# Decoder kernel on eight cores: loads issued one group behind another

### What is the reference?

```python
x = x + window_attention(layernorm(x))                      # 16 heads, window 64
x = x + cross_attention(layernorm(x), ctx_1024, mask)       # 8 heads of 64, 77 keys
x = x + routed_ffn(layernorm(x), w1, w2, w3, sw1, sw2, sw3) # 8 experts, top 2, and a shared one
x = x + delta_rule(layernorm(x), W_qkv, conv_w, W_z, W_out) # 16 value heads of 64, causal conv of 4 taps
x = x + cross_attention(ctx_1024, layernorm(x))             # 16 heads, with biases
x = x + quantised_ffn(layernorm(x), expert_w1, expert_w2)   # weights cut to -1, 0, 1 times a scale
```

### What does the change do?

SyncE issues the first loads as before, then each further group only when the semaphore of the group before it says that it has landed. The delta stage's two large loads become six, each with its own semaphore, and every consumer waits for the part it reads. The routed stage's load becomes two: what its first matmuls read, and the rest, for which the third expert matmul waits. The round trip of the bias pieces now stands behind the second half of the taps, and ahead of the last three groups.

```diff
--- before.py
+++ after.py
@@ -145,6 +145,10 @@
         self.loads[name] = (sem, pairs)
         return sem, 16 * len(pairs)
 
+    def wait(self, engine, name):
+        sem, pairs = self.loads[name]
+        engine.wait_ge(sem, 16 * len(pairs))
+
     def issue(self, queue, names):
         for name in names.split():
             sem, pairs = self.loads[name]
@@ -582,7 +586,8 @@
     parts = [T.early(f"routed_{n}", [3, E * 128], BF16) for n in ("b2_parts", "b3_parts")]
     weights = T.mem.load("routed_in", [
         (T.iota8[:, :], A["iota8"]), (gate[:, :], A["L0_ffn_gateT"]), (b1[:, :], A["L0_ffn_b1T"]),
-        *((w[:, :, :], A[f"L0_ffn_{n}"]) for w, n in ((w1, "w1T"), (w2, "w2T"), (w3, "w3T"), (sw1, "sw1T"), (sw2, "sw2T"), (sw3, "sw3T")))])
+        *((w[:, :, :], A[f"L0_ffn_{n}"]) for w, n in ((sw1, "sw1T"), (sw2, "sw2T"), (w1, "w1T")))])
+    later = T.mem.load("routed_later_in", [(w[:, :, :], A[f"L0_ffn_{n}"]) for w, n in ((w3, "w3T"), (w2, "w2T"), (sw3, "sw3T"))])
     of = lambda buf, h: buf[:, 4 * h:4 * h + 4, :]
     T.bias_parts = parts
 
@@ -630,6 +635,7 @@
             def step(b):
                 if h == 0:
                     pe.wait_ge(*T.bias_placed)
+                    pe.wait_ge(*later)
                     pe.wait_ge(*st.done("scalar", "xsT.1", b))
                 else:
                     pe.wait_ge(*st.done("vector", "x3.0", b))
@@ -817,11 +823,12 @@
         *((D_.tap_rows[8 * k:8 * k + 8, :], conv[k:k + 1, 0:1024].rearrange("o (c p) -> (o c) p", c=8)) for k in range(4)),
         (D_.after[:, :], A["after"]), (D_.upto[:, :], A["upto"]), (D_.causal[:, :], A["causal"]),
         (D_.nw[0:64, :], A["L1_attn_norm_weight"]), (D_.nw[64:128, :], A["L1_attn_norm_weight"])])
-    D_.taps_in = T.mem.load("delta_taps_in", [
-        *((D_.raw[k][:, :], A["L1_attn_WqkvT"][:, 1024 + 512 * k:1536 + 512 * k]) for k in range(2)),
-        *((D_.wv[:, k, :], conv[k:k + 1, 1024:2048].to_broadcast([128, 1024])) for k in range(4))])
-    D_.weights_in = T.mem.load("delta_in", [(D_.wqk[:, :], A["L1_attn_WqkvT"][:, 0:1024]), (D_.wz[:, :], A["L1_attn_WzT"]),
-                                            (D_.wout[:, :, :], A["L1_attn_WoutT"])])
+    D_.raw_in = T.mem.load("delta_raw_in", [(D_.raw[k][:, :], A["L1_attn_WqkvT"][:, 1024 + 512 * k:1536 + 512 * k]) for k in range(2)])
+    D_.taps_in = [T.mem.load(f"delta_taps_in{m}", [(D_.wv[:, k, :], conv[k:k + 1, 1024:2048].to_broadcast([128, 1024])) for k in (2 * m, 2 * m + 1)])
+                  for m in range(2)]
+    D_.wz_in = T.mem.load("delta_wz_in", [(D_.wz[:, :], A["L1_attn_WzT"])])
+    D_.wqk_in = T.mem.load("delta_wqk_in", [(D_.wqk[:, :], A["L1_attn_WqkvT"][:, 0:1024])])
+    D_.wout_in = T.mem.load("delta_wout_in", [(D_.wout[:, :, :], A["L1_attn_WoutT"])])
 
 
 class Holder:
@@ -868,7 +875,7 @@
 
         def z_ps(h):
             def step(b):
-                pe.wait_ge(*D_.weights_in)
+                pe.wait_ge(*D_.wz_in)
                 pe.wait_ge(*st.done("scalar", f"silu_v.{h}", b))
                 nc.tensor.matmul(bank(T, b, 0), D_.xT[:, b, 3:131], D_.wz[:, 512 * h:512 * h + 512], start=True, stop=True).then_inc(st.tensor[b], 1)
             return step
@@ -1222,7 +1229,7 @@
         def project(k):
             def step():
                 if k == 0:
-                    pe.wait_ge(*D_.weights_in)
+                    pe.wait_ge(*D_.wqk_in)
                     pe.wait_ge(*st.done("scalar", "taps"))
                     for b in range(B):
                         pe.wait_ge(*delta.done("scalar", "xT", b))
@@ -1644,7 +1651,7 @@
 
         def scale_out():
             act.wait_ge(*D_.small_in)
-            act.wait_ge(*D_.weights_in)
+            act.wait_ge(*D_.wout_in)
             nc.scalar.activation(D_.wout[:, :, :], D_.wout[:, :, :], ACT.Copy, scale=D_.nw[:, 0:1]).then_inc(st.scalar[0], 1)
         return {"sign.0": sign(0), "sign.1": sign(1), "decay_exp": decay_exp, "scale_out": scale_out}
 
@@ -1727,7 +1734,10 @@
 
         def taps(k):
             def step():
-                pool.wait_ge(*D_.taps_in)
+                if k == 0:
+                    pool.wait_ge(*D_.raw_in)
+                if k % 2 == 0:
+                    pool.wait_ge(*D_.taps_in[k // 2])
                 for c in range(2):
                     columns = slice(512 * c, 512 * c + 512)
                     mm = nc.gpsimd.tensor_tensor(D_.wv[:, k, columns], D_.wv[:, k, columns], D_.raw[c][:, :], ALU.mult)
@@ -1790,8 +1800,15 @@
 
         @block.sync
         def _(sp):
-            mem.issue(nc.sync, "x_in0 x_in1 x_in2 x_in3 consts_in quant_in0 context_in quant_in1 bias_in delta_small_in routed_in delta_taps_in delta_in quantised_in")
+            mem.issue(nc.sync, "x_in0 x_in1 x_in2 x_in3 consts_in quant_in0")
+            for behind, names in (("quant_in0", "context_in"), ("context_in", "quant_in1 bias_in delta_small_in"), ("quant_in1", "routed_in"), ("routed_in", "routed_later_in"),
+                                  ("routed_later_in", "delta_raw_in"), ("delta_raw_in", "delta_taps_in0"), ("delta_taps_in0", "delta_taps_in1")):
+                mem.wait(sp, behind)
+                mem.issue(nc.sync, names)
             prep["sync"]()
+            for behind, names in (("delta_taps_in1", "delta_wz_in"), ("delta_wz_in", "delta_wqk_in"), ("delta_wqk_in", "delta_wout_in quantised_in")):
+                mem.wait(sp, behind)
+                mem.issue(nc.sync, names)
             sp.wait_ge(*T.stages["conv"].done("tensor", "project.7"))
             mem.issue(nc.sync, "biased_in")
             for b in range(B):
```

### What does the profiler show before the change?

One profiled execution on the slowest core, in us unless ns is written; L12 is line 12 of the kernel. 1 busy time (PEld: TensorE's weight loads), 2 busy tenths in 40 slices (PEclk: granted clock), 3 DMA queues, 4 the chain that ended last, 5 costly groups with the idle time before them and its releaser, 6 DMA issues.

```text
span 395.8 us, 7191 instructions; the slowest of 8 cores (384.6 to 395.8 us)
## 1 busy us (share of the span) xinstructions
PE 330.1 (83%) x2829; PEld 249.8 (63%) x2829; DVE 286.6 (72%) x702; ACT 165.8 (42%) x357; POOL 115.9 (29%) x108
## 2 busy tenths in 40 slices
PE   3989387999999999990468137999999999999994
PEld 3436274788988754350124037997756996779994
DVE  4597738686765767669999999869491369974385
ACT  2198332476534316850425033131435534673340
POOL 2000026535873420698004100025020165004210
PEclk9988869799999999995659655555999999999999
DMA  6859930000000000000000000000000000000000
GB/s 181 253 155 199 190 124 3 2 2 2 1 2 2 0 0 2 0 0 0 20 19 2 1 2 2 2 0 2 0 2 2 3 2 0 2 2 2 2 1 28
DMA packets 11117, 12.00 MB, mean 30 GB/s; under 512 B 3350, under 2 KB 8774, under 8 KB 11084
## 3 DMA queue, kind: packets, MB, share of 16 engines
q1 hardware_dynamic: 10364, 11.22, 11.2%
q10 hardware_dynamic: 720, 0.33, 0.3%
HBM read 11.27 MB, written 0.27 MB: 29 GB/s over the span
## 4 chain that ended last, share of the span: by engine, by line
PE 36%; DVE 15%; ACT 1%; issue 1%; POOL 0%; DVEq 0%; ACTq 0%
PE ps L959 5%; PE ps L1532 4%; PE ps L865 4%; PE ps L1541 4%; DVE all_lanes L1105 3%; PE ps L942 3%; PE ps L934 3%; PE ps L951 2%; PE ps L976 2%; DVE delta_qk L1264 2%; DVE delta_prod L1301 2%; DVE delta_nb L1335 2%; DVE delta_x L1286 2%; DVE delta_x L1311 2%; PE ps L924 2%; PE ps L1405 1%
## 5 line engine op out<-in xcount | busy, mean ns | idle before, releaser
L196 POOL TENSOR_TENSOR rstd<-spread,minus_half 128x1 f32<-128x1 f32 x24 | 13.3, 559 | 111.2 <-DVE spread L189 111.2
L1080 POOL TENSOR_TENSOR delta_norm<-delta_norm,minus_half 128x8 f32<-128x8 f32 x8 | 13.6, 1696 | 86.4 <-DVE delta_norm L1132 86.4
L865 PE MATMUL ps<-delta_wv,delta_xT 128*128 128x512 f32 x64 | 29.4, 608 | 0.0
L1105 DVE TENSOR_TENSOR all_lanes<-ps,all_lanes 128x512 f32<-128x512 f32 x32 | 20.1, 683 | 6.6 <-POOL all_lanes L1073 6.5
L1073 POOL TENSOR_TENSOR all_lanes<-all_lanes,delta_beta 128x1024 f32<-128x1024 f32 x8 | 15.0, 1895 | 26.9 <-ACT all_lanes L1015 26.9
L1301 DVE TENSOR_TENSOR delta_prod<-delta_x 128x30 f32<-128x30 f32 (+14 forms) x60 | 21.3, 354 | 1.7
L1311 DVE TENSOR_TENSOR delta_x<-delta_x,delta_prod 128x30 f32<-128x30 f32 (+14 forms) x60 | 20.5, 342 | 1.6
L865 PEld LDWEIGHTS ps<-delta_wv,delta_xT 128*128 128x128 f32 x64 | 12.3, 197 | 14.4 <-issue 14.4
L959 PE MATMUL ps<-all_lanes 128*128 128x64 f32 x128 | 20.5, 331 | 0.0
L1065 POOL TENSOR_TENSOR all_lanes<-delta_upto,delta_gl 128x512 f32<-128x512 f32 x16 | 16.0, 1038 | 15.4 <-DVE delta_beta L1186 15.4
L959 PEld LDWEIGHTS ps<-all_lanes 128*128 128x128 f32 x128 | 19.7, 244 | 0.4
(11 more groups left out here) (286 smaller groups left out, 887.8 us busy)
## 6 DMA issues: line engine op xcount, KB each, us to landing
delta_wv<-in_L_attn_conv SPq DMA_DIRECT2D x4, 512.0 KB, 15.3
quant_n<-in_L_ffn_expert_w SPq DMA_DIRECT2D x1, 1024.0 KB, 7.5
early_context_wkv<-in_L_xattn_Wkv SPq DMA_DIRECT2D x1, 512.0 KB, 5.3
routed_w<-in_L_ffn_w1T SPq DMA_DIRECT2D x1, 512.0 KB, 3.7
routed_w<-in_L_ffn_w2T SPq DMA_DIRECT2D x1, 512.0 KB, 4.8
routed_w<-in_L_ffn_w3T SPq DMA_DIRECT2D x1, 512.0 KB, 5.6
early_delta_raw<-in_L_attn_WqkvT SPq DMA_DIRECT2D x2, 256.0 KB, 8.4
delta_wqk<-in_L_attn_WqkvT SPq DMA_DIRECT2D x1, 512.0 KB, 19.8
```

The lines of the kernel that those rows point to most:

```text
L865: mm = nc.tensor.matmul(bank(T, b, 0), D_.xT[:, b, k:k + 128], D_.wv[:, k, 512 * h:512 * h + 512], start=(k == 0), stop=(k == 3))
L1105: mm = nc.vector.tensor_tensor(by_key_head(out[h][:, b, :, :])[:, :, r, :, :], product, by_key_head(D_.gd[h][:, b, :, :])[:, :, r, :, :], ...
```

### What were the times without the change?

| what | value |
|---|---|
| time, median of 3 runs | 397.07 us (397.02 to 398.23) |
| span of the profiled execution, slowest core (core 7) | 395.8 us |
| spans of cores 0, 1, 2, 3 | 385.1, 384.6, 385.9, 387.8 us |
| spans of cores 4, 5, 6, 7 | 394.7, 395.3, 390.6, 395.8 us |
| busy on core 7: PE, VectorE, ScalarE, GpSimd | 330.1, 286.6, 165.8, 115.9 us |

### What was predicted before the run?

The prediction took the window stage to set the first 60 us, with an instruction-fetch stall on the path to the end: 397.1 minus 10.8 gives 386.3, plus some 2.5 us of stalls left, likeliest 389 us, range 384.5 to 396.

### Faster or slower?

New time over old: 0.9889, so faster.

The kernel after takes 392.48 us (median of 4 runs, 391.37 to 394.31) against 397.17 us (median of 4, one run more than in the table of before): a ratio of 0.9889, 95% interval 0.9858 to 0.9919. That is 4.7 us less. The profiled execution of 394.31 us has core 5 as its slowest, with a span of 392.5 us against 395.8 us before.

A forecast was written before the change was run, and what follows sets the result against it.

The forecast's parts named there:

- The mechanism: Window stage, slowest core: the 6.36 us gap between two groups of L220 matmuls is an instruction fetch stuck behind data loads.
- The stall: First output projection starts at 53.9 us on core 7, 43.1 on core 0; the whole 10.8 us was taken as removable.
- 386.3 us: Whole kernel: 397.1 minus 10.8, the time if core 7 came level with core 0, before 2.5 us of remaining stalls.
- The price never reaches the path: Late loads: each wait costs about 2 us, last load lands near 80 us, before first uses at 104.0, 107.0 and 149.8.
- The residue of stalls: After the change some 2.5 us of stalls stay, since single groups of loads still fill the DMA engines.
- the slower case: Context and routed stages: one or several fetches caught behind a 1 MB broadcast load, 401 us; chance of slower 0.11.
- bytes ahead of the fetch: DMA queue in the window stage: nearly 11 MB of loads outstanding before, at most about 1 MB ahead of a fetch after.

### Why was the prediction right, and where it was off?

**The mechanism was right, and it is the main cause.** The forecast was that a gap of 6.4 us between two groups of the same matmuls on the slowest core was PE waiting for instructions behind data on the DMA engines, and that issuing the loads one group behind another would remove it. Before, that gap was 5.3 to 8.5 us on four cores; after, it is on none. The trace shows the 16 KB instruction packet itself: on core 5 it runs from 47.0 to 50.1 us before and PE resumes at 51.3, and on all five cores with a gap there (the fifth had 2.0 us) PE resumes 1.2 to 1.4 us behind the packet's end; after the change it is there before it is needed. With the loads split the same way but issued without the waits, the gap is back at up to 7.2 us and the kernel takes 396.5 us, as before (ratio 1.0005). With the waits on the late loads alone it takes 390.9 us.

**The stall was mis-sized, and two errors nearly cancel.** The prediction put the whole 10.8 us by which the slow core 7 starts its output projection later than core 0 down to the stall (the spans of the two differ by 10.7). The gap on core 7 was 6.4 us. About 2.9 us were there already: the group just before it starts at 43.70 us on core 7 and at 40.82 on core 0. On core 7 the matmuls of the scores, four in 2.08 us, keep that pace until 19 us, while on core 0 the second set of them, at 13.6 us, takes 1.13. The last 1.5 us (10.8 less 6.4 and 2.9) come behind the gap and are its own price: with PE standing, the granted clock fell from 1.00 to 0.50, and eight transposes took 1.92 us and not 1.26. So the stall cost this core 7.9 us, and to take it away gives 389.2 us (an estimate, 397.1 less 7.9). That the forecast of 389 comes to the same is luck: it took 10.8 us away and put 2.5 us of stalls back that did not come. The change does not touch the slow start, so 386.3 us was never the floor. The same slow start, on other cores, is what the slowest cores have (388.5 and 388.9 us of span) in the kernel with the waits on the late loads alone, which takes 390.9 us.

**"The price never reaches the path" was the step that failed.** The prediction looked at the first uses of the large late loads, and there it was right: the last large load is issued at 70.2 us, the DMA engines are quiet by 74 (the prediction had the last load land near 80), and the first uses come at 99.7 us and later, without a wait. It missed the 12 small loads of the delta stage, of 0.2 to 128 KB. Two waits ahead of them in SyncE's chain were enough to make them late, because an operation of 0.17 us that reads one of them stands in VectorE's order amid the window stage. VectorE stood up to 8.1 us for them, where it had been 2.6 at most, and PE 7.15 us behind it on the slowest core, with the granted clock at 0.50 up to 41.0 us. The gap of 8.5 us on that core was gone, and its span fell only from 395.3 to 392.5 us. With these loads in the first batch that wait is zero on all cores, the slowest core's span is 389.0 us and not 392.5, and the kernel takes 390.9 us; the intervals of the two times overlap, so of the gain given back the spans tell more surely than the medians do.

**The residue of stalls was put too high, and the slower case did not come.** The prediction left 2.5 us of stalls; after the change the gap inside a group of these matmuls is zero on every core. A fetch that falls into the context or routed stage was the strongest way to a slower kernel. With the early waits kept and the large late loads issued all at once from 44 us on, the second packet starts at 54.5 to 59.5 us on seven cores and not at 42.5 to 53.5, and PE does not stand for it; the time is 392.9 us.

**What the queue holds matters too, and not only its depth.** The prediction spoke of bytes ahead of the fetch. With no waits at all, but the four taps loads (4 KB of source each, spread to 128 partitions) put behind the three weight matrices, the kernel takes 390.7 us against 396.5 with the taps in front. From 40 to 44 us core 5 moves 315 GB/s with the weights in front and 175 with the taps.

The Trainium skill, "DMA: Bandwidth & Descriptors", section on queues, rings and completion order, says that each DMA engine takes turns between the queue rows that have work, one packet at a time. By that rule the fetch would wait for about one packet of the loads' row on its DMA engine. The same section gives 9 to 17 descriptors as typical for a packet. On core 5, from 42.0 to 51.3 us, the trace has 374 pieces of data that take 95.5% of 16 engines, 0.38 us each on average; if each is one descriptor, the turn of the loads would last 3.4 to 6.5 us by an estimate from the two. The packet starts 9.2 us behind the start of the matmuls that precede its own. But the trace does not show when the fetch was asked for, so which of the two holds the packet back, the request or the turn, stays open.

### What carries over to other kernels?

A gap on an engine with "issue" as its releaser, between two groups of the same line and while the DMA engines are full, can be instruction fetch: look for the instruction queue's packet in the gap, and compare the cores with and without it. Keep slow transfers (one small row spread over all partitions) out of the queue at that moment, by their order alone if that is enough. When loads are chained behind each other, list the first reader of every load in its engine's order, the smallest loads above all: a tiny operation woven into another stage stops its whole engine. Count for a stop of PE also what it does to the granted clock behind it (1.5 us behind 6.4 here).

### What did the runs show of the hardware that was not expected?

- The packet that PE waited for took 3.0 us to move 16 KB while the taps loads ran on core 5, and 0.96 us after the change.
- PE resumed 1.2 to 1.4 us after the packet's end on all five cores where it stood for it (core 6: 44.9 and 46.21 us; core 5: 50.1 and 51.31).
- Lateness cost something for one packet alone. In the kernel with all late loads issued at once at 44 us the second packet was late on seven cores, and no matmul waited for it.
- On some cores, other ones in each execution, the first matmuls keep half their later pace until about 19 us. In the kernel with the small loads first, the four matmuls of one set of scores at 14.55 us on core 5 take 2.08 us and on core 7, at 13.16 us, 1.13. The granted clock of 10 to 20 us reads 1.00, the 2.4 GHz level, on both. But 2.08 us is also what a set of the same form takes on core 7 at 23.07 us, where it reads 0.50, the 1.2 GHz level: the pace of core 5 is that of the lower level, and the reading does not show it. It makes the first output projection 4 us late (46.5 against 42.5 us). What decides it was not looked into.
